# Key-head sums as accumulating float32 transposes, the gate's tanh gelu as one ScalarE function, and three weight units ahead of the first turn

### What is the reference?

```python
# attention without a softmax over tokens: heads meet within one token
qp = features(q); kp = features(k)             # sin and cos of random directions
kv = einsum('bhsf,bhsd->bsfd', kp, v)          # summed over heads
out = einsum('bhsf,bsfd->bhsd', qp, kv)
x = layernorm(x + out.reshape(b, s, HID) @ Wo.T + bo)
# feed-forward: 4-bit weights with a scale for each 32, dequantised
gate = x @ Wg.T                                 # 512 -> 4096
up = x @ Wu.T
gelu = tanh(0.7978845608028654 * (gate + 0.044715 * gate ** 3)) * gate * 0.5 + gate * 0.5
x = layernorm(x + (gelu * up) @ Wd.T)           # 4096 -> 512
```

### What does the change do?

Three things are changed. The matmuls of `sum_heads` get `is_transpose=True`: still one for each key head with the identity, accumulated in PSUM. The gelu becomes one ScalarE function that reads the gate's bank and writes the gelu; VectorE keeps the product with up. Three weight units, not five, are made ahead of the first turn, and turns 0 and 1 get one each. Beside this the spread and deviation of the norm's second half move ahead of turn 0's gelu on ScalarE, and the gate's matmul waits for the gelu of two turns before, up's for the product.

```diff
-            def gate_square(t):
+            def gelu_of(t):
                 _, _, lo, hi = TURNS[t]
                 act.wait_ge(gate_ready, t + 1)
                 ge(act, inter_ready, t - 1)
-                nc.scalar.activation(zbuf[:, t % 2, lo:hi], gate[t % 2][:, lo:hi], ACT.Square,
-                                     scale=GELU_A ** 0.5 / G_SCALE).then_inc(gate_squared, 1)
-
-            def tanh(t):
-                _, _, lo, hi = TURNS[t]
-                act.wait_ge(z_ready, t + 1)
-                nc.scalar.activation(zbuf[:, t % 2, lo:hi], zbuf[:, t % 2, lo:hi], ACT.Tanh,
-                                     scale=GELU_C / G_SCALE).then_inc(tanh_ready, 1)
+                nc.scalar.activation(gelu[:, t % 2, lo:hi], gate[t % 2][:, lo:hi], ACT.Gelu_apprx_tanh,
+                                     scale=1.0 / G_SCALE).then_inc(gelu_ready, 1)
...
-                if not squared_ahead(t):
-                    gate_square(t)
-                for step, n in SCALAR_MIDDLE.get(t, ()):
+                gelu_of(t)
+                for step, n in SCALAR_BETWEEN.get(t, ()):
                     steps[step](n)
                 for u in units_of_turn(t - 1)[-1:]:
                     weight_high(u)
-                tanh(t)
-                for step, n in SCALAR_BETWEEN.get(t, ()):
-                    steps[step](n)
-                if squared_ahead(t + 1):
-                    gate_square(t + 1)
                 inter_high(t)
...
-                dve.wait_ge(gate_squared, t + 1)
-                nc.vector.scalar_tensor_tensor(zbuf[:, b, lo:hi], zbuf[:, b, lo:hi], 1.0, gate[b][:, lo:hi],
-                                               ALU.add, ALU.mult).then_inc(z_ready, 1)
...
-                dve.wait_ge(tanh_ready, t + 1)
-                own.done(nc.vector.scalar_tensor_tensor(gelu[:, b, lo:hi], zbuf[:, b, lo:hi], 1.0, gate[b][:, lo:hi],
-                                                        ALU.add, ALU.mult))
+                dve.wait_ge(gelu_ready, t + 1)
                 dve.wait_ge(up_ready, t + 1)
                 ge(dve, inter_lo, t - 1)
-                nc.vector.scalar_tensor_tensor(inter32[:, b, lo:hi], up[b][:, lo:hi], 0.5 * INTER_SCALE / G_SCALE ** 2,
+                nc.vector.scalar_tensor_tensor(inter32[:, b, lo:hi], up[b][:, lo:hi], INTER_SCALE / G_SCALE,
                                                gelu[:, b, lo:hi], ALU.mult, ALU.mult).then_inc(inter_ready, 1)
...
                             prod[half][:, quarter * KT + h, g, :, :].rearrange("p t d -> p (t d)"), ident,
-                            start=(g == 0), stop=(g == KV_HEADS - 1))
+                            start=(g == 0), stop=(g == KV_HEADS - 1), is_transpose=True)
...
+                ge(pe, gelu_ready, t - 1)
+                hidden(gate[t % 2], 0, t).then_inc(gate_ready, 1)
                 ge(pe, inter_ready, t - 1)
-                hidden(gate[t % 2], 0, t).then_inc(gate_ready, 1)
                 hidden(up[t % 2], 1, t).then_inc(up_ready, 1)
...
-                 ("x1", 0), ("x1", 1), ("whi", 1), ("turned", 2), ("keep_high", 0), ("keep_high", 1), ("narrow", 3), ("whi", 2),
-                 ("narrow", 4), ("turned", 3), ("whi", 3), ("whi", 4), ("spread", 2)])
-SCALAR_EARLY = {}
-SCALAR_MIDDLE = {0: [("spread", 3), ("deviation", 1)]}
+                 ("x1", 0), ("x1", 1), ("whi", 1), ("turned", 2), ("keep_high", 0), ("keep_high", 1), ("whi", 2), ("turned", 3),
+                 ("spread", 2)])
+SCALAR_EARLY = {0: [("spread", 3), ("deviation", 1)]}
...
-                 ("keep_low", 1), ("dq", 3), ("wlo", 2), ("dq", 4), ("add", 2), ("wlo", 3), ("add", 3), ("wlo", 4), ("ln", 1)])
+                 ("keep_low", 1), ("wlo", 2), ("add", 2), ("add", 3), ("ln", 1)])
...
-FIRST_UNITS = 5
+FIRST_UNITS = 3
...
-    _count = 2 if _turn >= NT + FIRST_HALVES and (_turn % 2 == 1 or _turn == 3 * CHUNKS) else 0 if _turn < 2 else 1
+    _count = 2 if _turn >= NT + FIRST_HALVES and (_turn % 2 == 1 or _turn == 3 * CHUNKS) else 1
```

More of the change, by code:

```diff
@@ L65 @@
 ROUND = 1.5 * 2.0 ** 23
-GELU_C = 0.7978845608028654
-GELU_A = 0.044715
 RSQRT_SEED = float(0x5F3759DF - (2 << 23) - (1 << 31))
@@ L120, in turn_that_held @@
     return max((t for t in range(turn) if TURNS[t][1] == nt and TURNS[t][2] < hi and lo < TURNS[t][3]), default=-1)
-def squared_ahead(turn):
-    return 0 < turn < LAST and all(hi - lo == TB for _, _, lo, hi in TURNS[turn - 1:turn + 1])
 def unit_of(chunk, kind, n):
@@ L222, in build @@
         wqkv = ZC[:, :].rearrange("p (c h k n) -> p c h k n", c=2, h=2, k=KT)
-        zbuf = carve(ZC, 0, 2 * TB).rearrange("p (b n) -> p b n", b=2)
         gelu = carve(ZC, 8 * TB, 2 * TB).rearrange("p (b n) -> p b n", b=2)
@@ L299, in build @@
         gate_ready, up_ready = sem("gate_ready"), sem("up_ready")
-        gate_squared, z_ready, tanh_ready = sem("gate_squared"), sem("z_ready"), sem("tanh_ready")
+        gelu_ready = sem("gelu_ready")
         inter_ready, inter_hi, inter_lo = sem("inter_ready"), sem("inter_hi"), sem("inter_lo")
```

### What does the profiler show before the change?

One profiled execution on the slowest core, in us unless ns is written; L12 is line 12 of the kernel. 1 busy time (PEld: TensorE's weight loads), 2 busy tenths in 40 slices (PEclk: granted clock), 3 DMA queues, 4 the chain that ended last, 5 costly groups with the idle time before them and its releaser, 6 DMA issues.

```text
span 348.3 us, 5266 instructions; the slowest of 8 cores (346.1 to 348.3 us)
## 1 busy us (share of the span) xinstructions
PE 336.6 (97%) x1890; PEld 190.2 (55%) x1890; DVE 310.6 (89%) x626; ACT 192.0 (55%) x306; POOL 34.8 (10%) x24
## 2 busy tenths in 40 slices
PE   5999999999999999999999999999999999989992
PEld 1349589698776444444444444444444444557760
DVE  0879999899789999999999999999999999997575
ACT  2556896674764465364455456354555455544355
POOL 0600796701000000000000000000000000000000
PEclk9899999999999999999999999999999999999997
DMA  6985010024113323442233333233234323410003
GB/s 162 317 240 188 1 33 2 0 59 123 32 30 123 120 83 108 112 122 72 111 120 66 117 121 98 85 120 106 77 121 123 113 68 122 120 32 2 0 2 120
DMA packets 17545, 32.86 MB, mean 94 GB/s; under 512 B 1904, under 2 KB 2288, under 8 KB 17392
## 3 DMA queue, kind: packets, MB, share of 16 engines
q1 hardware_dynamic: 16944, 31.48, 29.9%
q10 hardware_dynamic: 576, 1.05, 1.1%
HBM read 31.48 MB, written 1.05 MB: 93 GB/s over the span
## 4 chain that ended last, share of the span: by engine, by line
PE 79%; DVE 10%; issue 5%; DMA 3%; ACT 2%; SPq 0%; ACTq 0%
PE bank L1058 37%; PE bank L1068 18%; PE bank L1026 8%; PE bank L947 4%; PE bank L1007 3%; PE bank L1043 3%; DVE weights L856 3%; DMA zone_a<-xblk 2%; PE bank L979 2%; PE bank L967 2%; DVE zone_c L903 1%; DMA code_ring<-codes 1%; DVE zone_d L873 1%; PE bank L956 1%; DVE zone_c L894 1%
## 5 line engine op out<-in xcount | busy, mean ns | idle before, releaser
L1058 PE MATMUL bank<-x_transposed,zone_a 128*128 128x512 f16 (+1 forms) x384 | 65.0, 326 | 1.0 <-DVE zone_c L907 1.0
L1058 PE MATMUL bank<-x_transposed,weights 128*128 128x512 f16 (+1 forms) x360 | 64.6, 336 | 0.0
L856 DVE SCALAR_TENSOR_TENSOR weights<-fp_bits,scale_ring 128x1024 f32<-128x1024 fp8e5 x48 | 59.3, 1235 | 0.2
L1058 PEld LDWEIGHTS bank<-x_transposed,zone_a 128*128 128x128 f16 x384 | 37.4, 98 | 28.0 <-issue 2.0
L1058 PEld LDWEIGHTS bank<-x_transposed,weights 128*128 128x128 f16 x360 | 35.1, 98 | 28.3 <-issue 1.0
L514 ACT ACTIVATE zone_c<-bank 128x512 f32<-128x512 f32 (+1 forms) x39 | 20.0, 513 | 42.2 <-PE bank L1058 42.2
L1058 PE MATMUL bank<-x_transposed,zone_b 128*128 128x512 f16 x192 | 42.7, 379 | 0.0
L560 ACT ACTIVATE zone_d<-zone_c 128x512 f16<-128x512 f32 (+1 forms) x39 | 21.5, 551 | 36.6 <-DVE zone_c L907 36.6
L494 ACT ACTIVATE codes<-code_ring 128x512 uint8<-128x512 uint8 x48 | 29.8, 621 | 8.4 <-DMA code_ring<-codes 5.3
L1068 PE MATMUL bank<-zone_a,zone_d 128*128 128x512 f16 x144 | 33.5, 379 | 0.0
L1068 PE MATMUL bank<-weights,zone_d 128*128 128x512 f16 x144 | 33.5, 379 | 0.0
(11 more groups left out here) (115 smaller groups left out, 465.1 us busy)
## 6 DMA issues: line engine op xcount, KB each, us to landing
code_ring<-codes SPq DMA_DIRECT2D x48, 256.0 KB, 3.0
scale_ring<-scales SPq DMA_DIRECT2D x48, 256.0 KB, 2.7
zone_a<-wqkv ACTq DMA_DIRECT2D x4, 256.0 KB, 8.9
zone_a<-xblk SPq DMA_DIRECT2D x4, 256.0 KB, 8.5
zone_a<-wqkv SPq DMA_DIRECT2D x4, 256.0 KB, 10.2
rows<-x_rows SPq DMA_DIRECT2D x1, 1024.0 KB, 17.4
wo_rows<-wo SPq DMA_DIRECT2D x1, 1024.0 KB, 20.2
out<-rows SPq DMA_DIRECT2D x4, 256.0 KB, 2.1
```

Of the source, the lines that this page charges most:

```text
L856: nc.vector.scalar_tensor_tensor(by_nibble(two(W32, u, UW)), by_nibble(two(BITS, u, UW).bitcast(F8)), FP4_BITS * FFN_SCALE, two(SCL, u, UC ...
L1058: last = nc.tensor.matmul(ps[:, lo:hi], hidden_weight(c, m, kt, a, nt), xt[:, h, kt, lo:hi], start=(kt == 0 and a + h == 0), stop=(kt == K ...
```

### What were the times without the change?

| | |
|---|---|
| time, median of 3 runs | 352.56 us (350.43 to 375.67) |
| span of the profiled execution, slowest core | 348.3 us |
| TensorE busy | 336.6 us, 97% |
| VectorE busy | 310.6 us, 89% |
| ScalarE busy | 192.0 us, 55% |
| GpSimd busy | 34.8 us, 10% |
| first feed-forward matmul | 89.43 us |
| granted TensorE clock, 48 to 112 us | 1.00 |

### What was expected?

The prediction took TensorE, busy 97% of the span, to bound the kernel. From 352 us it took 5 us for the earlier first turn and 1 us for the gelu: 346.0 us, range 342.5 to 350.0.

### Faster or slower?

Change in run time: -1.2%.

The changed kernel takes 346.65 us (median of 4 runs, 345.58 to 347.12) against 351.5 us of the kernel before: ratio 0.9875, 95% interval 0.984 to 0.991. That is 1.25% faster, about 4.4 us. The profiled execution has a span of 344.8 us where it had 348.3 us.

The account below looks back on a forecast made before the run.

Parts of the forecast that it names:

- A sum costs 119 ns for 225, and 5 us of 13.6 are kept: Key-head sums before the first turn: 128 matmuls at 119 ns save 13.6 us; first turn starts 5 us earlier.
- Two waits: TensorE ahead of the first turn: some 4 us around 57 to 66 us, about 1.5 us for the normalised rows.
- The one between the two projections: TensorE's wait for the low half that the second output projection needs, written by VectorE at 65.49 to 66.17: some 3 us.
- The gelu is worth 1 us, since TensorE is the limit of the turns: 39 turns: VectorE loses 45.7 us of gelu work, but TensorE is busy 58.96 of 60 us, so 1 us is gained.
- With two weight units moved into the half turns, VectorE keeps just ahead of TensorE there, at about 4.3 us a turn against 3.9, with its reserve: Half turns: about 7 us of VectorE work moves there from before the first turn, and VectorE still keeps ahead.
- The case against: Projections and early half turns: after its waits TensorE runs at half speed, costing 6 us; no faster, about 352 us.
- The sum, 352 - 5 - 1: Whole kernel: 352 us less 5 us before the first turn and 1 us for the gelu gives 346 us.

### Why was the prediction right, and where a step of it was not?

The forecast was 346.0 us with a range of 342.5 to 350.0; the time is 346.65 us. The main cause of the outcome: the key-head sums as float32 transposes let the first feed-forward turn start 5.1 us earlier, and about half of this is kept, only because VectorE no longer makes weight units 3 and 4 ahead of the norm of the second half of the tokens. From the first sum to the end the kernel before took 298.4 to 299.2 us and the changed one 294.9 to 295.3. With the transposes alone it took 298.8 to 300.3 us, so nothing was gained. With the transposes and the new gelu, but five units ahead as before, it took 298.0 and 298.3. With the rest of the change but without the transposes it took 299.9 to 300.5.

- *A sum costs 119 ns for 225, and 5 us of 13.6 are kept.* Held. The 128 sums took 7.21 + 3.66 + 3.66 us where they took 14.56 + 7.31 + 7.31. In the chain of waits of the changed kernel, core 2, 32 of them take 3.49 us, 109 ns each, where one took 225 ns: 2.06 times as fast (last row of this section). The Trainium skill, "TensorE: Matmul & The Clock Gate", section Terms, calls the transpose mode 4 times faster for float32; in this kernel the measurement decides, and it is 2.06. Two waits came as forecast: 4.5 to 5.0 us before the first projection and about 1.7 us before the normalised rows. The one between the two projections, forecast at 3 us, was 0.8 to 1.1 us on the five cores where the timeline shows it, as the first projection ran at the lower clock. First sum to first turn went from 40.0 to 34.94 us, forecast 35.1.
- *The gelu is worth 1 us, since TensorE is the limit of the turns.* Right for the full turns: they and what follows them took 1.0 + 0.2 us less. It missed 1.2 us in the half turns (the first six turns, of 256 tokens each): with the transposes, three units ahead and the old gelu those took 26.25 us, with the new one 25.07, and the whole from the first sum on took 297.1 to 297.8 us. So of the 45.7 us taken off VectorE about 2.4 us reached the end.
- *With two weight units moved into the half turns, VectorE keeps just ahead of TensorE there, at about 4.3 us a turn against 3.9, with its reserve.* This step failed. The half turns took 25.07 us instead of 22.50, and the 2.57 us that this costs is half of what the transposes brought. The sum of work was put against the sum of work, and what counts is when one result is there: 0.90 us were waited for unit 3's low half (the low float16 part of its weights) and 1.57 us for the low halves of the second half of the normalised rows, which stood behind work on units 3 and 4 in VectorE's order. With the rows' low halves moved ahead of unit 3's low half the half turns took 23.38 to 23.40 us. The 4.3 us was too high as well: behind the waits VectorE took 3.9 us a turn, as TensorE did, and it had no reserve, busy 11.90 of 12.00 us (last of the windows below).
- *The case against: TensorE at its lower clock through the projections and the early half turns, at a cost of 6 us.* The clock did fall to 0.51 after the 4.5 us wait, but only the first projection ran at it. It cost nothing there: the second projection waited for a low half that VectorE has done at 66.7 us (first row). VectorE, then windows (busy us of PE, PEld, DVE, ACT, POOL; granted clock; DMA), of the changed kernel, core 2:

```profile
66.01 0.68 DVE L804 SCALAR_TENSOR_TENSOR zone_c<-bank,zone_c 128x512 f16<-128x512 f32 x1
...
57.00:60.00 3.00, 0.00 (x0) 0.00 (x0) 3.00 (x4) 2.64 (x5) 0.00 (x0) 1.00 0.00 0
60.00:67.00 7.00, 5.49 (x13) 1.79 (x14) 5.85 (x7) 6.91 (x10) 6.25 (x4) 0.51 0.00 0
67.00:70.00 3.00, 3.00 (x18) 1.69 (x17) 3.00 (x3) 0.15 (x1) 1.33 (x1) 1.00 0.02 5
...
100.00:112.00 12.00, 12.00 (x85) 8.07 (x83) 11.90 (x29) 6.56 (x12) 0.00 (x0) 1.00 0.37 125
```

- *The sum, 352 - 5 - 1.* 5.1 and 1.2 us less, 2.57 more make 3.7 us from the first sum to the end in the profiled executions, where 6 was forecast; the ratio of the timed runs gives 4.4 us (3.2 to 5.6). From 352 us that would have given 348.3. That the time came so near 346.0 is luck: the kernel before took 351.5 us beside it, not 352, and the medians of the timed runs lie 4.85 us apart, 1.2 more than that.

That one function replaces two at no cost on ScalarE was taken for granted and holds: for 128x512 the gelu took 593 ns, as the Square did (593), and the tanh 613; ScalarE's busy time fell from 192.0 to 176.4 us. This agrees with the Trainium skill, "ScalarE: Activation LUTs", section What ACT_TABLE_LOAD costs, by which every function runs at one element a cycle for each lane. The row of the chain of waits of the changed kernel, core 2, that has the 109 ns:

```profile
76.21 3.49 PE bank L1001 x32
```

### What carries over to other kernels?

A faster stage on the busiest engine brings only what the other engines' orders can pass on: follow the next results (here the norm of the second half, behind the work on two weight units) and move what stands ahead of them in the same change. Work that is taken from the front comes back later; check it not by its total against the other engine's, but result by result, at the first places where it is needed. And where an engine idles for another's result in its fixed order, look for work behind it that is ready: two operations moved up there were worth 1.68 us.

### What did the runs show of the hardware?

Float32 transposes accumulate in PSUM over eight key heads here, and a 128x128 one leaves one record of TensorE and about 109 ns, where the float32 matmul with the identity leaves two and takes 225 ns.

The clock fell in one more place, and not on every core. On two of four cores with the rows' low halves moved ahead, and on one of four with the old gelu, it went to 0.50, the lower of its two levels, at about 73 to 74 us, after the wait for the normalised rows and while float32 transposes ran; the last sum then took 4.87 to 5.16 us, not 3.66, and the first turn started 1.6 to 2.0 us later. Windows of TensorE with the low halves ahead, core 2:

```profile
70.00:72.00 2.00, 0.24 (x2) 1.00 0.00 0
72.00:74.00 2.00, 2.00 (x12) 0.70 0.00 0
74.00:76.00 2.00, 2.00 (x11) 0.50 0.75 262
76.00:78.00 2.00, 2.00 (x20) 0.94 0.36 131
```

TensorE is busy for 2.00 of 2.00 us here at a clock of 0.50. The Trainium skill, "TensorE: Matmul & The Clock Gate", Part 4: PE-mode transpose, says that a transpose doesn't count as busy for the clock in the way that a matmul does. The fall goes with it. Other rows don't: the clock is back at 0.94 in the last window, while the transposes of the fourth sum still run (to 78.2 us), and in the changed kernel the same sum took 3.66 us on all eight profiled cores, at a clock of 1.00. Nor does the length of the wait before it part the two cases: it was 1.76 us on all three cores where the clock fell, and 1.75 to 1.77 us on seven of the eight cores of the changed kernel where it didn't. What brought the clock down stays open.
